# A decoder layer on one core: 32x32 products for the triangular solution, no work on zero states, and the output projection moved from the FFN stage into the delta stage behind the chunk's solution on TensorE

## The chip, the core and the metric

The kernel runs on one core of a Trainium2 chip. TensorE multiplies matrices, VectorE (DVE) and ScalarE (ACT) work on tiles, GpSimd (POOL) does too, and SyncE (SP) issues the DMAs. The metric is the device time of one execution in microseconds, lower is better. Everything is float32. A product of the program is two instructions for TensorE in this precision, which is why the profile counts 16 where the program has 8 heads.

## The reference, cut to what matters

```
# x: [4, 512, 256]; 8 heads of 128; 16 tiles of 128 rows, 4 per sequence
n = layernorm(x, ln1_w, ln1_b)
q = l2norm(silu(n @ Wq)); k = l2norm(silu(n @ Wk)); v = silu(n @ Wv)
beta = sigmoid(n @ Wb); alpha = sigmoid(n @ Wa)
# S starts at zero for each sequence and head
S = a_t * (S - b_t k_t (k_t S)) + b_t k_t v_t ;  o_t = q_t S      (512 steps)
x1 = x + o.reshape(b, t, H * V) @ Wo
h = layernorm(x1, ln2_w, ln2_b)
x2 = x1 + gelu(h @ W1 + b1) @ W2 + b2
x = layernorm(x + x2)
# then: auto-correlation attention against ctx (FFT, top 12 delays) with layernorm,
# and a mixture of 8 experts (top 1) with layernorm
```

The kernel does the recurrence in chunks of 128 rows. For each chunk and head it needs the inverse of a unit triangular 128x128 matrix; its four 32x32 diagonal blocks are inverted on VectorE, and the rest is put together from them by products.

## The kernel before

It runs as five blocks, one after the other, each with its own semaphores: projection, delta, FFN, attention, experts. An engine runs its instructions in the order written, so the order of the calls in each engine's function is the order of the work.

**Projection stage** (`project_stage`). For n = 0 to 15, with a lag of two chunks: TensorE makes six products of 512 columns (L511), transposes k of chunk n-2 (L536) between the third and fourth, and multiplies k by itself (`key_products`, L546) behind the sixth. ScalarE applies SiLU and makes squares; VectorE copies k_t out (L374), reduces the squares (L381) and multiplies k k^T with the decays into `a_t` (L395); GpSimd normalises q and k (`unit`, L414 and L416) and adds the mask (`far`, L421). SP stores q, k, v, k_t, `a_t` and the diagonal blocks. The inverse of the diagonal blocks (`solve_steps`, L119 and L122, 31 steps of two instructions for 128 blocks) is done for two groups of four chunks here, in three pieces each, in chunks 7 to 9 and 12 to 14, each piece behind the copy of k_t. The other two groups are done in the delta stage.

**Delta stage** (`delta_stage`). Per chunk, on TensorE: `k_state` (k times the state), `t64`, `q_state`, the transposes of the next q, `solve_rhs` (the chunk's solution y), `x32` and the k q products of the next chunk, `new_state`, `outputs`, and `t10`, `t32`, `x64` of the next chunk. `x32`, `t10`, `t32`, `x64` and `t64` build the triangular inverse `tinv_t` from its diagonal blocks; `x32` and `t32` use the whole array with operands that are mostly zero (`dsel`, and `y32`, which was set to zero once). VectorE: `right_side` (L952), `q_decayed` (L960), a first piece of solve steps, `attention` (L967), `states` (L974), a second piece. GpSimd: `state_decayed`, `k_weighted`, `k_decayed` for the next chunk, `far` for the one after. ScalarE copies out of PSUM and makes the exponentials. SP loads in two parts per chunk (`load_early`, `load_late`) and stores o. A sequence starts from a zero state because the factors of the chunk before it are set to zero (`keep`), so every chunk runs the same instructions.

**FFN stage** (`ffn_stage`). Per tile n TensorE does FFN1 (L1153), the output projection of tile n+2 (`attn`, L1135, with o loaded back), the transposes of z of tile n+1 (L1143) and FFN2 (L1163). VectorE does `after_ffn(n)` (total L1243, moments, output L1246) and `after_attn(n+2)` (x1 L1229, moments, z L1235, base L1236). Moments are four small VectorE instructions with a power on GpSimd in between.

## Time and profile before

| | us |
|---|---|
| runs shown, median of 3 | 1248.35 (1246.66 to 1249.27) |
| profiled execution, whole | 1251.58 |
| profiled execution, span of its instructions | 1249.8 |

The same execution by stage, busy time of each engine in us (the clock is the mean granted one, 1.00 being 2.4 GHz):

| stretch | stage | TensorE | VectorE | ScalarE | GpSimd | clock |
|---|---|---|---|---|---|---|
| 0 to 292 | projection | 243.40 | 167.26 | 160.10 | 151.57 | 0.94 |
| 292 to 621 | delta | 304.99 | 170.99 | 161.98 | 142.26 | 0.95 |
| 621 to 809 | FFN | 175.09 | 64.95 | 50.69 | 17.42 | 0.97 |
| 809 to 1250 | attention, experts | 347.74 | 232.51 | 101.50 | 100.86 | 0.89 |

A busy engine in such a table is one that has an instruction in hand. On TensorE the duration of an instruction overlaps the next one, so the time that a group of products costs is read from its start to the start of the next group.

### The profile page before, as it was taken

What the parts mean: (1) busy time and instruction counts of PE and PEld (TensorE: products, weight loads), DVE (VectorE), ACT (ScalarE), POOL (GpSimd) and SP (SyncE); (2) the same over time, 40 slices, a digit from 0 to 9 for tenths busy, and PEclk for the clock granted to TensorE, in tenths of its full rate; (3) what the DMA queues carried; (4) which work ended last, traced back from release to release, by engine and by line L of the source; (5) the groups of instructions that cost most, each with busy time, mean ns of one, the idle gap of its engine ahead of it and who ended that gap; (6) DMA issues with size and microseconds to landing.
All of it is one profiled execution on the core that took longest, in us unless ns stands there. A gap on an engine that the chain in (4) does not pass through costs nothing. (4 is left out here: it accounts for less than half of the span.)

```text
span 1249.8 us, 18897 instructions
## 1 busy us (share of the span) xinstructions
PE 1071.2 (86%) x6423; PEld 860.1 (69%) x6424; DVE 635.7 (51%) x1479; ACT 474.3 (38%) x1031; POOL 412.1 (33%) x270
## 2 busy tenths in 40 slices
PE   5999979861989999999789999778978633999996
PEld 5455545442989999999779999667757431767764
DVE  4334894961477498322323333227778540555554
ACT  4676656531544555555322222224414100122221
POOL 1476556552245445445101100134220113122222
PEclk9999989875989999999989999979989756999999
DMA  5367648457975876775111111094000083011110
GB/s 178 120 242 262 211 155 315 175 213 238 300 239 187 268 214 201 252 218 177 62 58 51 50 50 34 13 365 132 1 0 1 0 264 125 23 33 31 31 31 1
DMA packets 116633, 172.40 MB, mean 138 GB/s; under 512 B 61521, under 2 KB 83924, under 8 KB 114390
## 3 DMA queue, kind: packets, MB, share of 16 engines
q1 hardware_dynamic: 114694, 167.30, 40.4%
q0 software_dynamic: 1872, 4.22, 1.0%
q8 instruction: 41, 0.67, 0.2%
q14 instruction: 26, 0.21, 0.1%
HBM read 107.54 MB, written 64.86 MB: 138 GB/s over the span
## 5 line engine op out<-in xcount | busy, mean ns | idle before, releaser
L511 PE MATMUL pj_p<-pj_w_qkv,pj_n_t 128*128 128x512 f32 x384 | 177.5, 613 | 9.3 <-ACT pj_act L470 9.3
L511 PEld LDWEIGHTS pj_p<-pj_w_qkv,pj_n_t 128*128 128x128 f32 x384 | 72.8, 197 | 91.9 <-issue 78.8
L1963 PE MATMUL ex_h_ps<-expert_w,ex_x_t 128*128 x184 | 84.5, 603 | 1.5 <-issue 1.0
L1982 PE MATMUL ex_y_ps<-ex_w,ex_h_t 128*128 x368 | 83.3, 379 | 2.2 <-DVE ex_h_t L2138 2.2
L1020 POOL TENSOR_TENSOR dl_decay<-dl_gb,mask_far 128x1024 f32<-128x1024 f32 x16 | 37.9, 2370 | 141.1 <-DVE dl_attn_t L967 102.4
L470 ACT ACTIVATE pj_act<-pj_p 128x512 f32<-128x512 f32 x96 | 54.2, 595 | 61.4 <-PE pj_p L511 61.3
L1982 PEld LDWEIGHTS ex_y_ps<-ex_w,ex_h_t 128*128 128x128 f32 x368 | 68.2, 190 | 11.2 <-issue 2.9
L1270 POOL TENSOR_TENSOR ff_rstd<-ff_var,ff_half 128x1 f32<-128x1 f32 x32 | 17.3, 541 | 169.7 <-DVE ff_var L1215 169.7
L414 POOL TENSOR_TENSOR pj_rn<-pj_rn,pj_half 128x16 f32<-128x16 f32 x16 | 46.5, 2905 | 81.0 <-DVE pj_rn L386 80.6
L1135 PE MATMUL ff_at<-ffn_Wo,ff_o_t 128*128 128x256 f32 x256 | 60.7, 392 | 9.5 <-DMA ff_o_t<-o_dram 8.8
L2138 DVE TENSOR_SCALAR ex_h_t<-ex_ht,ex_b_now 128x128 f32<-128x128 f32 x184 | 49.7, 343 | 33.1 <-PE ex_ht L1974 30.1
L1194 ACT ACTIVATE ff_g_t<-ff_f,ffn_b 128x128 f32<-128x128 f32 x128 | 36.5, 368 | 77.6 <-PE ff_f L1153 77.6
L1153 PEld LDWEIGHTS ff_f<-ff_h_t,ffn_W 128*128 128x128 f32 x512 | 59.6, 192 | 1.9 <-ACT ff_h_t L1187 1.1
L1153 PE MATMUL ff_f<-ff_h_t,ffn_W 128*128 128x128 f32 x512 | 59.9, 275 | 0.9 <-ACT ff_h_t L1187 0.9
L1135 PEld LDWEIGHTS ff_at<-ffn_Wo,ff_o_t 128*128 128x128 f32 x256 | 49.1, 197 | 16.5 <-DMA ff_o_t<-o_dram 9.0
L1163 PE MATMUL ff_f<-ffn_W,ff_g_t 128*128 128x256 f32 x256 | 58.0, 380 | 1.2 <-ACT ff_g_t L1194 1.2
L2038 ACT ACTIVATE ex_row<-ex_x_in 128x258 f32<-128x258 f32 x23 | 9.6, 418 | 130.2 <-DVE ex_result L2155 130.2
L1963 PEld LDWEIGHTS ex_h_ps<-expert_w,ex_x_t 128*128 128x128 f32 x184 | 33.8, 194 | 36.1 <-issue 36.1
L416 POOL TENSOR_TENSOR pj_act<-pj_act,pj_rn 128x2048 f32<-128x2048 f32 x16 | 57.9, 3620 | 1.3
L2197 POOL TENSOR_TENSOR ex_rstd<-ex_var,ex_half 128x1 f32<-128x1 f32 x23 | 13.0, 567 | 129.2 <-DVE ex_var L2162 129.2
L381 DVE TENSOR_REDUCE pj_ss<-pj_sq 128x16 f32<-128x2048 f32 x16 | 36.5, 2282 | 32.8 <-ACT pj_sq L477 32.8
L1163 PEld LDWEIGHTS ff_f<-ffn_W,ff_g_t 128*128 128x128 f32 x256 | 47.4, 190 | 7.2 <-ACT ff_g_t L1194 1.4
(277 smaller groups left out, 2357.8 us busy)
## 6 DMA issues: line engine op xcount, KB each, us to landing
qkv_dram<-pj_act SPq DMA_DIRECT2D x16, 1536.0 KB, 5.8
pj_decay<-grow_dram SPq DMA_DIRECT2D x16, 512.0 KB, 4.5
kt_dram<-pj_k_t SPq DMA_DIRECT2D x16, 512.0 KB, 6.5
at_dram<-pj_a_t SPq DMA_DIRECT2D x16, 512.0 KB, 2.9
dl_gb<-grow_dram SPq DMA_DIRECT2D x16, 512.0 KB, 4.5
dl_k_t<-kt_dram SPq DMA_DIRECT2D x16, 512.0 KB, 5.5
dl_q_in<-qkv_dram SPq DMA_DIRECT2D x16, 512.0 KB, 6.3
dl_a_t<-at_dram SPq DMA_DIRECT2D x16, 512.0 KB, 6.9
```

The lines of the kernel that those rows point to most:

```text
L381: nc.vector.tensor_reduce(ss[:], sq[:].rearrange("p (h d) -> p h d", d=HD), AX, ALU.add).then_inc(ss_ready, 1)
L414: nc.gpsimd.tensor_tensor(rn[:, u, :], rn[:, u, :], half[:], ALU.pow).then_inc(pow_ready, 1)
L416: nc.gpsimd.tensor_tensor(qk, qk, rn[:, u, :].unsqueeze(2).broadcast_to([P, 2 * H, HD]), ALU.mult).then_inc(unit_ready, 1)
L470: nc.scalar.activation(act[:, n % SLOTS, j * 512:(j + 1) * 512], proj[(6 * n + c) % 4][:], ACT.Silu).then_inc(act_ready, 1)
L511: last = nc.tensor.matmul(proj[(6 * n + c) % 4][:], n_t[:, n, k, :], w_qkv[:, k, j * 512:(j + 1) * 512], start=(k == 0), stop=(k == KD - 1))
L1020: nc.gpsimd.tensor_tensor(decay[:], gb[n % 2][:], mask_far[:].unsqueeze(1).broadcast_to([P, H, P]), ALU.add).then_inc(far_ready, 1)
L1135: last = nc.tensor.matmul(ps_at[:], o_t[u][:, h, :], wo[:, h, :], start=(h == 0), stop=(h == H - 1))
L1153: last = nc.tensor.matmul(ps_f1[f // 4][:, f % 4, :], w1[:, k, f * P:(f + 1) * P], h_t[:, k, :], start=(k == 0), stop=(k == KD - 1), skip_ ...
L1163: last = nc.tensor.matmul(ps_f2[:], g_t[:, f, :], w2[:, f, :], start=(f == 0), stop=(f == FT - 1))
L1963: last = nc.tensor.matmul(ps_h[i][:], x_t[:, k, :], w1[:, ds(e, 1), k, i * 512:(i + 1) * 512].rearrange("p o f -> p (o f)"), start=(k == 0 ...
L1982: last = nc.tensor.matmul(ps_y[:], h_t[:, f, :], w2[:, ds(e, 1), f, :].rearrange("p o d -> p (o d)"), start=(f == 0), stop=(f == FT - 1))
L2138: V.tensor_scalar(h_t[:, 4 * i + f, :], ps_ht[i][:, f, :], b1_now[:, 4 * i + f:4 * i + f + 1], 0.0, ALU.add, ALU.max).then_inc(relu_ready, 1)
```

## The change

The triangular solution: `a_t` is no longer stored and loaded whole, but in the parts that are used (`a_top`, `a_low`, then `a01`, `a23`, `a64`); `x32` is two products of 32x32 per head, `t10` is part of `t32`, which is three of 32x32 per head. Zero states: the first chunk of a sequence leaves out `k_state`, `q_state`, `right_side`, `q_decayed`, `k_decayed` and `state_decayed` (its state is a copy), the last one leaves out `new_state`, `states` and the load and weighting of k; `keep` is gone. The output projection is `project(n - 1)` behind `solve_rhs(n)`, from a single `o_sb`, into the bank of the first four heads' outputs; `residual(n - 1)` on VectorE makes x1 and x + b2 + x1. `q_state(n)` moves behind the next chunk's k q products, `t32` ahead of `outputs`. The FFN stage has no projection, no store and load of o; its order on VectorE is now `before_ffn(n + 1)`, `after_ffn(n)`. The steps of the block solution in the projection stage lie in chunks 6 to 9 and 12 to 15, in three pieces per chunk; the stored solution of the second group goes out at n = 17. The FFN's weights, but Wo and b2, are loaded behind chunk 3's data. The delta stage's first loads wait for no memset.

```diff
@@ project_stage, VectorE
             for n in range(NT + LAG):
                 m = n - LAG
-                if n == 1:
-                    dve.wait_ge(eg_ready, 2)
...
+                solve_part(n, 0)
                 if m >= 0:
                     for g in range(NG):
...
                         nc.vector.tensor_copy(k_t[m % 2][:, g * GH:(g + 1) * GH, :], tk[g][:]).then_inc(kt_copied, 1)
-                solve_part(n)
+                solve_part(n, 1)
...
+                solve_part(n, 2)
                 if m >= 0:
...
-                        nc.vector.tensor_tensor(a_t[m % 2][:, g * GH:(g + 1) * GH, :], kk[g][:],
-                                                decay[m % DECAYS][:, g * GH:(g + 1) * GH, :], ALU.mult).then_inc(at_ready, 1)
-            dve.wait_ge(scalars_ready, 3)
+                        mine = slice(g * GH, (g + 1) * GH)
+                        nc.vector.tensor_tensor(a_top[m % 2][:, :, mine, :].rearrange("p b h i -> p h b i"),
...
+                        nc.vector.tensor_tensor(a_low[m % 2][:, mine, :], kk[g][:, :, LOW], decay[m % DECAYS][:, mine, LOW],
+                                                ALU.mult).then_inc(at_ready, 1)
@@ delta_stage, TensorE
                 for h in range(H):
-                    last = nc.tensor.matmul(l32[:, h, :, :], a_t[n % 2][:, h, :], dsel[n % 2][:, h, :, :],
+                    nc.tensor.matmul(l32[Q1, h, :], a01[n % 2][Q0, h, :], ltop[n % 2][Q0, h, Q0],
+                                     start=True, stop=True, skip_group_check=True)
+                    last = nc.tensor.matmul(l32[Q3, h, :], a23[n % 2][Q2, h, :], ltop[n % 2][Q2, h, Q0],
                                             start=True, stop=True, skip_group_check=True)
                 last.then_inc(x32_done, 1)
...
+            def t32(n):
+                pe.wait_ge(y32_ready, n + 1)
+                pe.wait_ge(tri_loaded[n % 2], 16 * NB * (n // 2 + 1))
+                diag = tinv_t[n % 2]
+                for h in range(H):
+                    nc.tensor.matmul(l32[Q1, h, :], diag[Q1, h, Q1], y32[Q1, h, :],
+                                     start=True, stop=True, skip_group_check=True)
+                    nc.tensor.matmul(l32[Q2, h, :], y32[Q3, h, :], diag[Q3, h, Q3],
+                                     start=True, stop=True, skip_group_check=True)
+                    last = nc.tensor.matmul(l32[Q0, h, :], y32[Q1, h, :], diag[Q1, h, Q1],
+                                            start=True, stop=True, skip_group_check=True)
+                last.then_inc(t32_done, 1)
...
+            def project(n):
+                if n == 0:
+                    pe.wait_ge(wo_loaded, 16)
+                pe.wait_ge(o_copied, 2 * n + 2)
+                for h in range(H):
+                    last = nc.tensor.matmul(at, o_sb[:, h, :], wo[:, h, :], start=(h == 0), stop=(h == H - 1),
+                                            skip_group_check=True)
+                last.then_inc(at_done, 1)
...
             for n in range(NT):
                 more = n + 1 < NT
-                k_state(n)
+                if not first(n):
+                    k_state(n)
                 t64(n)
-                q_state(n)
                 if more:
                     q_transposes(n + 1)
                 solve_rhs(n)
+                if n:
+                    project(n - 1)
                 if more:
                     x32(n + 1)
                     kq_products(n + 1)
-                new_state(n)
+                if not first(n):
+                    q_state(n)
+                if not final(n):
+                    new_state(n)
+                if more:
+                    t32(n + 1)
                 outputs(n)
                 if more:
-                    t10(n + 1)
-                    t32(n + 1)
                     x64(n + 1)
+            project(NT - 1)
@@ delta_stage, VectorE
+            def residual(n):
+
+                if n == 0:
+                    dve.wait_ge(b2_loaded, 16)
+                dve.wait_ge(at_done, n + 1)
+                nc.vector.tensor_tensor(x1_all[:, n, :], at, x_all[:, n, :], ALU.add).then_inc(x1_ready, 1)
+                dve.wait_ge(x1_ready, n + 1)
+                nc.vector.tensor_tensor(x_all[:, n, :], x_all[:, n, :], b2[:], ALU.add).then_inc(xb_ready, 1)
+                dve.wait_ge(xb_ready, n + 1)
+                nc.vector.tensor_tensor(x_all[:, n, :], x_all[:, n, :], x1_all[:, n, :], ALU.add).then_inc(base_ready, 1)
@@ ffn_stage
 TensorE
                 ffn1(n)
-                if has(n, 2):
-                    attn(n + 2, u)
                 if has(n, 1):
                     z_transposes(n + 1)
                 ffn2(n)
 VectorE
             def step(n, u):
+                if has(n, 1):
+                    before_ffn(n + 1)
                 after_ffn(n, u)
-                if has(n, 2):
-                    after_attn(n + 2, u)
```

How the instructions stand now, at three places. First TensorE in the delta stage, a chunk that is neither first nor last of its sequence. Before (`dl_l` are the small PSUM tiles of the triangular solution, `dl_u` the updates, `dl_q` q and k q, `dl_o` the outputs):

```order
L781 MATMUL dl_u<-dl_state,dl_kg_t 128x128 x8
L770 MATMUL dl_l<-dl_tinv_t,dl_y 64x64 x8
L802 MATMUL dl_o<-dl_qg_t,dl_state 128x128 x8
L721 MATMUL dl_q<-ident,dl_q_in 128x128 x8
L791 MATMUL dl_u<-dl_v_in,dl_tinv_t 128x128 x8
L738 MATMUL dl_l<-dl_dsel,dl_a_t 128x64 x8
L730 MATMUL dl_q<-dl_q_t,dl_k_t 128x128 x8
L811 MATMUL dl_u<-dl_y,dl_k_in 128x128 x8
L820 MATMUL dl_o<-dl_attn_t,dl_y 128x128 x8
L748 MATMUL dl_l<-dl_y,dl_tinv_t 32x32 x8
L755 MATMUL dl_l<-dl_tinv_t,dl_y 128x64 x8
L762 MATMUL dl_l<-dl_ltop,dl_a_t 64x64 x8
```

The same place now, from `k_state` on, down to the first products of the next chunk's `x32` (there are eight such pairs, then the k q products, and three 32x32 products per head in `t32`):

```order
L821 MATMUL dl_u<-dl_state,dl_kg_t 128x128 x8
L811 MATMUL dl_l<-dl_tinv_t,dl_y 64x64 x8
L755 MATMUL dl_q<-ident,dl_q_in 128x128 x8
L837 MATMUL dl_u<-dl_v_in,dl_tinv_t 128x128 x8
L884 MATMUL dl_o<-ffn_Wo,dl_o_sb 128x256 x8
L779 MATMUL dl_l<-dl_ltop,dl_a 32x32
L781 MATMUL dl_l<-dl_ltop,dl_a 32x32
```

`q_state` has left the place between `t64` and the transposes, the projection of the chunk before has come in behind the solution (L837), and the single wide `x32` is now a row of small products.

Second, VectorE in the projection stage around the first piece of the solution. Before, in chunks 6 and 7:

```order
L374 COPY pj_k_t<-pj_tk 128x512 x2
L381 TENSOR_REDUCE pj_ss<-pj_sq 128x16
L386 TENSOR_SCALAR pj_rn<-pj_ss 128x16
L395 TENSOR_TENSOR pj_a_t<-pj_kk,pj_decay 128x512 x2
L374 COPY pj_k_t<-pj_tk 128x512 x2
L340 MEMSET pj_upper 128x1024
```

Now, in chunk 6:

```order
L340 MEMSET pj_upper 128x1024
L344 MEMSET pj_upper 128x32
L118 TENSOR_TENSOR pj_outer<-pj_blocks,pj_upper 128x31
L121 TENSOR_TENSOR pj_upper<-pj_upper,pj_outer 128x31
L118 TENSOR_TENSOR pj_outer<-pj_blocks,pj_upper 128x60
L121 TENSOR_TENSOR pj_upper<-pj_upper,pj_outer 128x30x2
L371 COPY pj_k_t<-pj_tk 128x512 x2
L118 TENSOR_TENSOR pj_outer<-pj_blocks,pj_upper 128x87
```

The piece of the solution, and with it its wait for the loaded blocks, has moved from behind the copy of k_t to ahead of it.

Third, VectorE in the FFN stage, one tile of the steady part. Before:

```order
L1243 TENSOR_TENSOR ff_total<-ff_f,ff_base 128x256
L1211 BN_STATS ff_stats<-ff_total 128x6
L1213 BN_AGGR ff_mv<-ff_stats 128x2
L1215 TENSOR_SCALAR ff_var<-ff_mv 128x1
L1217 SCALAR_TENSOR_TENSOR ff_shift<-ff_mv,ff_rstd 128x1
L1246 TENSOR_SCALAR x_rows<-ff_total,ff_rstd,ff_shift 128x256
L1229 TENSOR_TENSOR ff_x<-ff_at,x_rows 128x256
L1211 BN_STATS ff_stats<-ff_x 128x6
```

Now:

```order
L1275 TENSOR_TENSOR ff_total<-ff_f,x_rows 128x256
L1251 BN_STATS ff_stats<-ff_total 128x6
L1253 BN_AGGR ff_mv<-ff_stats 128x2
L1255 TENSOR_SCALAR ff_var<-ff_mv 128x1
L1257 SCALAR_TENSOR_TENSOR ff_shift<-ff_mv,ff_rstd 128x1
L1278 TENSOR_SCALAR x_rows<-ff_total,ff_rstd,ff_shift 128x256
L1251 BN_STATS ff_stats<-x_all 128x6
```

The x1 sum (L1229) is gone from between the output and the next moments, and those moments now belong to tile n+1, counted from the FFN2 that comes next, where they belonged to a tile one further ahead.

## Rows read from the trace of the kernel before

**Rows 1.** Timeline, TensorE, delta stage, one chunk: start us, duration us, engine, line

```profile
591.60 2.05 PE L802 MATMUL dl_o<-dl_qg_t,dl_state 128*128 128x128 f32 x16
...
594.37 1.95 PE L791 MATMUL dl_u<-dl_v_in,dl_tinv_t 128*128 128x128 f32 x16
596.15 1.90 PE L738 MATMUL dl_l<-dl_dsel,dl_a_t 128*128 128x64 f32 x16
597.88 2.00 PE L730 MATMUL dl_q<-dl_q_t,dl_k_t 128*128 128x128 f32 x16
599.73 1.95 PE L811 MATMUL dl_u<-dl_y,dl_k_in 128*128 128x128 f32 x16
601.51 1.95 PE L820 MATMUL dl_o<-dl_attn_t,dl_y 128*128 128x128 f32 x16
603.39 0.69 PE L748 MATMUL dl_l<-dl_y,dl_tinv_t 32*32 32x32 f32 x16
604.01 2.00 PE L755 MATMUL dl_l<-dl_tinv_t,dl_y 128*128 128x64 f32 x16
605.94 1.14 PE L762 MATMUL dl_l<-dl_ltop,dl_a_t 64*64 64x64 f32 x16
607.01 2.05 PE L781 MATMUL dl_u<-dl_state,dl_kg_t 128*128 128x128 f32 x16
608.99 1.14 PE L770 MATMUL dl_l<-dl_tinv_t,dl_y 64*64 64x64 f32 x16
```

**Rows 2.** Waits, TensorE, 306 to 620: us in total, times, longest

```profile
PE dl_u L791 <- DVE dl_v_in L952: 6.1, 4, 4.7
```

**Rows 3.** Timeline, FFN stage; in brackets the idle time before and its releaser

```profile
695.33 3.63 PE L1135 MATMUL ff_at<-ffn_Wo,ff_o_t 128*128 128x256 f32 x16
698.80 0.38 PE L1143 MATMUL ff_z_ps<-ident,ff_z 128*128 128x128 f32 x2
...
788.19 3.73 PE L1153 MATMUL ff_f<-ff_h_t,ffn_W 128*128 128x128 f32 x32
...
791.14 0.42 DVE L1229 TENSOR_TENSOR ff_x<-ff_at,x_rows 128x256 f32<-128x256 f32 x1
...
791.97 1.14 ACT L1194 ACTIVATE ff_g_t<-ff_f,ffn_b 128x128 f32<-128x128 f32 x4 [0.64 <-PE ff_f L1153]
...
793.82 0.44 PE L1143 MATMUL ff_z_ps<-ident,ff_z 128*128 128x128 f32 x2 [1.89 <-DVE ff_z L1235]
...
797.55 3.73 PE L1153 MATMUL ff_f<-ff_h_t,ffn_W 128*128 128x128 f32 x32
```

**Rows 4.** Timeline, projection stage, TensorE and VectorE, selected

```profile
109.77 5.32 PE L511 MATMUL pj_p<-pj_w_qkv,pj_n_t 128*128 128x512 f32 x12
...
122.73 5.32 PE L511 MATMUL pj_p<-pj_w_qkv,pj_n_t 128*128 128x512 f32 x12
...
144.30 3.70 DVE L119 TENSOR_TENSOR pj_outer<-pj_blocks,pj_upper 128x240 f32<-128x240 f32 x1
...
208.03 1.95 PE L546 MATMUL pj_kk<-pj_k_t 128*128 128x128 f32 x16
...
210.54 0.91 DVE L340 MEMSET pj_upper<- 128x1024 f32 x1 [6.61 <-DMA solved_dram<-pj_lower]
...
236.85 6.41 PE L511 MATMUL pj_p<-pj_w_qkv,pj_n_t 128*128 128x512 f32 x8 [4.21 <-ACT pj_act L470]
...
244.88 5.32 PE L511 MATMUL pj_p<-pj_w_qkv,pj_n_t 128*128 128x512 f32 x12
```

**Rows 5.** Costliest groups, the page: count, busy us, mean ns, idle before

```profile
L1020 POOL TENSOR_TENSOR dl_decay<-dl_gb,mask_far 128x1024 f32<-128x1024 f32 x16 | 37.9, 2370 | 141.1 <-DVE dl_attn_t L967 102.4
```

**Rows 6.** Timeline, from the delta stage's end to the first FFN1

```profile
615.71 1.95 PE L820 MATMUL dl_o<-dl_attn_t,dl_y 128*128 128x128 f32 x16
...
633.19 0.43 DVE L1211 BATCH_NORM_STATS2 ff_stats<-ff_x 128x6 f32<-128x256 f32 x1
...
638.11 3.84 PE L1153 MATMUL ff_f<-ff_h_t,ffn_W 128*128 128x128 f32 x32 [0.90 <-ACT ff_h_t L1187]
```

More of the change, by code:

```diff
@@ L165, in project_stage @@
         k_t = [sb(f"k_t{u}", [P, H, P]) for u in range(2)]
-        a_t = [sb(f"a_t{u}", [P, H, P]) for u in range(2)]
+        a_top = [sb(f"a_top{u}", [P, 2, H, BS]) for u in range(2)]
+        a_low = [sb(f"a_low{u}", [P, H, P // 2]) for u in range(2)]
         solve = solve_tiles(sb)
@@ L565, in _, with delta_stage, first, final @@
                     key_products(m)
-def delta_stage(nc, a, ident, scalars, mask_far, ffn_weights, scratch, o_dram):
-    qkv_dram, grow_dram, kt_dram, at_dram, blocks_dram, solved_dram = (
-        scratch[c] for c in ("qkv", "grow", "kt", "at", "blocks", "solved"))
+def delta_stage(nc, a, ident, x_rows, x1_all, scalars, mask_far, ffn_weights, scratch):
+    qkv_dram, grow_dram, kt_dram, at32_dram, at64_dram, blocks_dram, solved_dram = (
+        scratch[c] for c in ("qkv", "grow", "kt", "at32", "at64", "blocks", "solved"))
+    x_all = x_rows[:, :, 0:D]
+    wo, b2 = ffn_weights["Wo"], ffn_weights["b2"]
+    def first(n):
+        return n % CB == 0
+    def final(n):
+        return n % CB == CB - 1
+    def later(n):
+        return n - (n + CB - 1) // CB
+    def passing(n):
+        return n - n // CB
+    def inner(n):
+        return later(n) - n // CB
+    def key_loads(n):
+        return sum(not final(m) for m in range(n % 2, n + 1, 2))
     with ExitStack() as ctx:
@@ L907, in o_copies @@
             def o_copies(n):
+                if n:
+                    act.wait_ge(at_done, n)
                 for g in range(NG):
[L909 to L911 removed]
                     act.wait_ge(o_done, 2 * n + g + 1)
[L913 to L915 removed]
+                    copy(o_sb[:, heads(g), :], ob[g][:], o_copied)
             q_copies(0)
[L917 removed]
+            y32_copy(0)
             decays(0, 0)
             decays(0, 1)
[L920 removed]
             lt32_copies(0)
[L922 removed]
             for n in range(NT):
                 more = n + 1 < NT
[L925 removed]
+                y64_copy(n)
+                if more and not first(n + 1):
                     exp_rows(n + 1)
@@ L999, in _ @@
                 more = n + 1 < NT
-                right_side(n)
-                if more:
+                if not first(n):
+                    right_side(n)
+                if more and not first(n + 1):
                     q_decayed(n + 1)
+                if n:
+                    residual(n - 1)
                 solve_part(n, 0)
@@ L1005, in _ @@
                     attention(n + 1)
-                states(n)
+                if not final(n):
+                    states(n)
                 solve_part(n, 1)
+            residual(NT - 1)
         @block.gpsimd
@@ L1045, in _ @@
             far(0)
-            k_decayed(0)
             for n in range(NT):
-                state_decayed(n)
+                if not first(n) and not final(n):
+                    state_decayed(n)
                 lower_part(n)
@@ L1051, in _ @@
                     far(1)
-                k_weighted(n)
-                if n + 1 < NT:
+                if not final(n):
+                    k_weighted(n)
+                if n + 1 < NT and not first(n + 1):
                     k_decayed(n + 1)
@@ L1072, in ffn_stage @@
         g_t = sb("g_t", [P, FT, P])
-        base = [sb(f"base{u}", [P, D]) for u in range(2)]
         total = sb("total", [P, D])
@@ L1111, in has @@
             return not isinstance(n, int) or n + k < NT
-        @block.sync
-        def _(sp):
-            def load(n, u):
-                row = n * P if isinstance(n, int) else sp.snap(n * P)
-                if not (isinstance(n, int) and n < 2):
-                    sp.wait_ge(attn_done, n - 1)
-                sp.dma_start(o_t[u][:], o_dram[ds(row, P), :].rearrange("p (h t) -> p h t", h=H)).then_inc(o_loaded[u], 16)
-            load(0, 0)
-            load(1, 1)
-            with sp.Fori(1, NT // 2) as j:
-                load(2 * j, 0)
-                load(2 * j + 1, 1)
         @block.tensor
         def _(pe):
-            def attn(n, u):
-                pe.wait_ge(o_loaded[u], 16 * (n // 2 + 1) if isinstance(n, int) else 8 * n + (16 if u == 0 else 8))
-                if not (isinstance(n, int) and n == 0):
-                    pe.wait_ge(x1_ready, n)
-                for h in range(H):
-                    last = nc.tensor.matmul(ps_at[:], o_t[u][:, h, :], wo[:, h, :], start=(h == 0), stop=(h == H - 1))
-                last.then_inc(attn_done, 1)
             def z_transposes(n):
```

397 lines of the change are left out of this document (187 added, 210 removed).

## The prediction

> **What bounds the kernel now.** I read the busy table by stage first, then TensorE's timeline of one chunk of the delta stage, its waits, the same for one tile of the FFN stage, and VectorE beside both.
>
> In the delta stage one late chunk [rows 1] shows TensorE's product groups start to start with no gap; the reader is to take the difference of two starts as the price of a group, not the duration printed. Over the stage TensorE waits for VectorE only 6.1 us in all, 4.7 of it in one place [rows 2], where VectorE was busy with steps of the block solution. So there TensorE's issue time is the bound, and every product that leaves or comes counts in full, except where VectorE holds a chunk up.
>
> In the FFN stage TensorE is also the bound, but closely followed: the last full tile, which has no projection between FFN1 and FFN2 to cover it, waited 1.89 us for z [rows 3]. In the projection stage TensorE bounds the plain chunks (12.96 us, 109.77 to 122.73) and VectorE those with solve steps: from 122.73 to 244.88 lie eight chunks, 122.15 us for 103.7, so 18.4 us are lost [rows 4].
>
> **Products that go from the delta stage.** Prices from rows 1, in us: 16 instructions of the full array (8 heads, two each) take 1.78 to 1.89; `x32` 1.73, `t10` 0.62, `t32` 1.93. `k_state` I take at 1.98 where a small product follows it and `q_state` at 1.9.
> - First chunk of each of four sequences: `k_state` and `q_state` go, 4 x 3.9 = 15.5.
> - Last chunk of each: `new_state` goes, 4 x 1.8 = 7.1.
> - The small products: 16 x (1.73 + 0.62 + 1.93) = 68.5 go. In their place stand 16 + 24 products of 32x32 per chunk, 80 instructions. The only 32x32 products of the trace are those of `t10`: 0.62 / 16 = 39 ns each; the 64x64 ones take 1.07 / 16 = 67 ns [rows 1]. I take 39, the same shape: 3.10 per chunk, 49.6 in all. I add 0.15 per chunk, 2.4, since a large product group is slower by 0.1 to 0.2 when a small one follows it (1.88 and 1.93 against 1.78) and there are more such changes. Gain 16.5. Ends for this term: a quarter of the 128-column price, 28 ns, would give 14 us more; 67 ns is rival 2.
>
> Sum removed: 39 us. The VectorE wait of before, 4.7 us with the slow clock behind it, goes too since that piece of the solution is shorter: TensorE's granted clock falls to its lower level (1.2 GHz) after such waits and the products behind one of 4.21 us took 6.41 us for eight where twelve take 5.3 [rows 4]. I take 6.1 + 4 = 10 back. The front of the stage gains 2 more: q is transposed when q alone has landed.
>
> **What comes into it.** The projection, sixteen instructions of 256 columns, took 3.47 a tile in the FFN stage (695.33 to 698.80) [rows 3]. Fifteen of them lie inside the loop: 52 us, and since TensorE is the bound nothing hides them. Each waits for the o copies of the chunk before, which are long done. Behind it on TensorE stand `x32` and the k q products, 3.1 us, and only then `q_state`, which needs VectorE's first residual sum (0.42 us): covered.
> On VectorE `residual` waits for the projection with the solve steps queued behind it, about 3.6 us idle per chunk. In the plain chunks nobody misses it. In solve chunks VectorE is then late at `right_side` of the next chunk, because `right_side` is now needed earlier (`q_state` no longer stands between `k_state` and the solution) and because steps that work only in SBUF get stuck while GpSimd works: a step of 0.4 us took 3.70 [rows 4]. Behind `states` come up to four GpSimd instructions (2.37 us the longest, [rows 5]) of which each holds one step. Eight step instructions then end some 10 us after `states`, wanted after 8: about 2 us of wait in each of four places (chunks 1, 2, 6, 9; elsewhere the next chunk needs no `right_side` or GpSimd has less to do), 8 us; bounds 0 and 4 x 4.7. In first chunks `t64` follows `x64` at once and meets the y64 copy, 3 x 0.8; the last chunk 0.9: 3.3 together.
> Delta stage: -39 - 10 - 2 + 52 + 8 + 3.3 = **+12**; bounds -10 and +23, rival 2 aside.
>
> **Hand-over.** From the last `outputs` (615.71) to the first FFN1 product (638.11) it is 22.4 us [rows 6]: a store of o, its load, two projections at the lower clock. Now: outputs 1.9, copies 0.95, the last projection 3.7, residual 1.5, block change 1, then from the moments (633.19) to FFN1 4.9 as before: 14.0. **-8.5**; bounds -11 and -6.
>
> **FFN stage.** From the first FFN1 (638.11) to the last (797.55) there are 15 tiles of 10.63 us [rows 3, 6]. The projection's 3.47 goes, but not the time: VectorE now goes, for each tile, total(n-1), output(n-1), moments(n+1), z(n+1), and TensorE puts the transposes of z(n+1) ahead of FFN2(n). It is a closed loop of those and FFN2. The tile without a projection shows it: 788.19 to 797.55 is 9.36 us with 1.89 of wait for z [rows 3]. The x1 sum in it (791.14, 0.45 with its gap) has moved out: 8.9. I add 0.2 for operands that are now addressed by the loop's index and for the loop's end, which comes to lie on this chain; the trace shows neither, bounds 0 and 0.6. 15 x (10.63 - 9.1) = **-23**; bounds -26 and -17. What is late next is GELU: its second half ends at 793.11 (791.97 + 1.14), 0.7 before z. The idle share is small enough that I leave the clock at its upper level: after waits of 1.89 us the next products ran at full rate.
>
> **Projection stage.** The mask copy and three small scalar instructions go (below 1 us). Each chunk's `a_t` is now made by four VectorE instructions of 256 elements instead of two of 512, about +0.4 us, and SP issues eight stores instead of six, +0.9. The solution is spread over chunks 6 to 9 and 12 to 15 in twelve pieces. That looks like relief, but each first piece stands ahead of the copy of k_t, on which TensorE waits. In chunk 12 it waits for the stored solution, as now (6.61 us, to 210.54) [rows 4], but before k_t instead of behind it, and the stores are issued about 1.2 us later: the wait ends near 211.8, then come the memsets (1.1), two steps (1.0) and half the copy (0.7), 214.6, where TensorE had begun its k k products at 208.03: about 7 us of wait. In chunk 6 it waits the same way for the blocks to land: about 2 us. In the other six VectorE has 5.9 us of own work, 7 of steps and two steps stuck behind GpSimd for up to 3.7 and 2.4: 16 us against TensorE's 13. Sum about 12 us in the first group and 13 in the second, 7 more than the 18.4 of before. At the end only 3 of the 7 are left, since GpSimd no longer copies the solution ahead of the last normalisation; but the last stored solution now goes out behind everything and lands some 5 later. +8. In return the delta stage's first load no longer waits for memsets (-4). **+4**; bounds -18, if all the loss of before vanished, and +12.
>
> **Sum.** 4 + 12 - 8.5 - 23 = -15.5, from the profiled execution's 1251.6 us to 1236. That execution is 3.2 above the median of the runs, so the runs should show **1233**. The last two stages are untouched.
>
> **Rivals.**
> 1. The 32x32 products overlap. Neighbours lie in different rows of the array (rows 0 to 31 and 64 to 95 in `x32`). If every second one costs nothing, 80 instructions take 1.55 us per chunk, 25 us less in all: **1208**. Against it speaks that the trace has no pair of that kind, and `t10` at 39 ns is above what its columns would take from the 128-column price. The Trainium skill (TensorE: Matmul & The Clock Gate, section on packing small matmuls) says such products run concurrently, some 4 ns apart; by that rule this rival would be the forecast, and no row here shows it. Chance 0.13.
> 2. Slower. Changing the place in the array between neighbours costs a refill, so that each of the 80 instructions costs like a 64x64 one, 67 ns [rows 1]: 28 ns x 80 x 16 = 36 us, **1269**. It decides from 51 ns on (15.5 us over 1280 instructions). For it: groups are slower where the shape changes. Against it: `t32` starts straight behind `t10` without a gap. Chance 0.13.
> 3. The spread solution works as drawn up: VectorE's slack hides the pieces and the projection stage gains 14 instead of losing 4: **1215**. For it: VectorE idles in plain chunks; against it the three waits named. Chance 0.14.
> 4. The waits for VectorE in the delta stage bring the slow clock each time, 4 x 3 us, and GELU and z together hold the FFN tile at 9.6: about 1253 less what is uncertain, **1250**. Chance 0.12.
> 5. The edit does not do what it says in one part: z is late by the full wait and the FFN stage keeps 10.6 us a tile. Then 1233 + 23 = **1256**. The 9.36 us tile excludes nearly all of it. Chance 0.04.
>
> **How the numbers follow.** The forecast's own neighbourhood (1220 to 1245) holds 0.44, the rivals 0.13, 0.13, 0.14, 0.12, 0.04. The range leaves out most of rival 2 and the outer part of rival 1: 1207 to 1257. A measurement of this kernel tells about 0.2% from no change (1245.9 to 1250.8). Faster: 0.44 + 0.27 and part of rival 4, 0.72; same 0.08; slower 0.20.
>
> **What would show it.** `x32` should take 1.2 us and `t32` 1.9; inner delta chunks about 21 us, first ones 17.7, last ones 19. FFN tiles should come every 9.1 us with TensorE waiting for z, and the wait before the k k products in chunk 12 should be 5 to 8 us. Wrong would be the whole picture if TensorE in the delta stage waited for the projection's o copies, or if the FFN tiles came every 7.3 us.

## The result, and the profile after

| | before | after |
|---|---|---|
| median of the runs on one chip, us | 1248.76 (4 runs, 1246.66 to 1249.27) | 1206.09 (4 runs, 1204.91 to 1208.46) |
| ratio, 95% interval | | 0.9664 (0.9645 to 0.9683) |
| span of the profiled execution | 1249.8 | 1203.1 |

The change gains 42.7 us where 15.5 were forecast: 1206.1 lies 27 us below the forecast of 1233 and 1 us below the range. The marks between the stages divide the difference of the two profiled executions:

| stretch, by the same marks | before | after | difference | forecast |
|---|---|---|---|---|
| start to the first load of the delta stage | 296.19 | 297.36 | +1.2 | +4 |
| from there to the last `outputs` | 319.52 | 308.34 | -11.2 | +12 |
| to the first FFN1 | 22.40 | 12.44 | -10.0 | -8.5 |
| first FFN1 to the last one | 159.44 | 136.13 | -23.3 | -23 |
| to the end (last FFN2, attention, experts) | 452.3 | 448.8 | -3.4 | 0 |
| sum | | | -46.7 | -15.5 |

The last line is not a gain of the change: in the profiled executions of this study the stretch from the last FFN2 to the end, whose code no version touches, takes between 443 and 450 us. So most of the miss, 23 of 27 us, lies in the delta stage. Its timeline on TensorE, one chunk that is neither first nor last of its sequence (columns as in [rows 1]; each x1 row is one 32x32 instruction, 32 of them in `x32`, four shown):

```profile
506.80 1.95 PE L837 MATMUL dl_u<-dl_v_in,dl_tinv_t 128*128 128x128 f32 x16
508.59 3.62 PE L884 MATMUL dl_o<-ffn_Wo,dl_o_sb 128*128 128x256 f32 x16
512.14 0.21 PE L779 MATMUL dl_l<-dl_ltop,dl_a 32*32 32x32 f32 x1
512.14 0.21 PE L781 MATMUL dl_l<-dl_ltop,dl_a 32*32 32x32 f32 x1
512.19 0.19 PE L779 MATMUL dl_l<-dl_ltop,dl_a 32*32 32x32 f32 x1
512.20 0.19 PE L781 MATMUL dl_l<-dl_ltop,dl_a 32*32 32x32 f32 x1
...
512.76 2.05 PE L767 MATMUL dl_q<-dl_q_t,dl_k_t 128*128 128x128 f32 x16
514.65 1.95 PE L854 MATMUL dl_o<-dl_qg_t,dl_state 128*128 128x128 f32 x16
516.44 1.95 PE L863 MATMUL dl_u<-dl_y,dl_k_in 128*128 128x128 f32 x16
518.95 2.05 PE L875 MATMUL dl_o<-dl_attn_t,dl_y 128*128 128x128 f32 x16
520.93 1.14 PE L801 MATMUL dl_l<-dl_ltop,dl_a 64*64 64x64 f32 x16
522.00 2.05 PE L821 MATMUL dl_u<-dl_state,dl_kg_t 128*128 128x128 f32 x16
523.98 1.14 PE L811 MATMUL dl_l<-dl_tinv_t,dl_y 64*64 64x64 f32 x16
525.05 1.09 PE L755 MATMUL dl_q<-ident,dl_q_in 128*128 128x128 f32 x8
```

From 508.59 to 512.76 projection and `x32` take 4.17 us; the projection alone took 3.47 [rows 3], so `x32` costs 0.70, 0.62 of it from its first instruction on. The products of one pair (L779 and L781) lie at different places of the array, a place being the 32 rows and 32 columns of it that a product uses; they start within 0.01 us of each other. From 516.44 to 518.95 `new_state` and `t32` take 2.51; `new_state` alone was 1.78 [rows 1], so `t32` costs 0.73. Together 1.43 us a chunk, where the forecast had 3.25 and the old forms, `t10` included, took 4.28. The chunk takes 19.18 (506.80 to 525.98), where the forecast said about 21.

TensorE's waits, 306 to 620 (the same view as [rows 2]):

```profile
PE dl_u L837 <- DVE dl_v_in L1010: 7.6, 2, 4.3
...
PE dl_l L811 <- ACT dl_y L920: 2.7, 4, 0.7
```

and one of the two long ones in the timeline:

```profile
356.27 3.48 PE L837 MATMUL dl_u<-dl_v_in,dl_tinv_t 128*128 128x128 f32 x16 [4.30 <-DVE dl_v_in L1010]
359.59 1.68 PE L884 MATMUL dl_o<-ffn_Wo,dl_o_sb 128*128 128x256 f32 x7
```

Behind the wait the solution takes 3.32 us (356.27 to 359.59) for 1.79. The granted clock is 0.50 from 356 to 358 us, that is 1.2 GHz, and 1.00 again from 360 on: the slow clock of the forecast's rival 4 is there too. (The last row counts only those of its 16 instructions that lie before the end of the view.) VectorE ahead of it:

```profile
345.48 1.67 DVE L118 TENSOR_TENSOR dl_outer<-dl_blocks,dl_upper 128x247 f32<-128x247 f32 x1
347.18 2.00 DVE L121 TENSOR_TENSOR dl_upper<-dl_upper,dl_outer 128x247 f32<-128x247 f32 x1
349.21 2.00 DVE L118 TENSOR_TENSOR dl_outer<-dl_blocks,dl_upper 128x252 f32<-128x252 f32 x1
351.24 2.45 DVE L121 TENSOR_TENSOR dl_upper<-dl_upper,dl_outer 128x252 f32<-128x252 f32 x1
353.73 0.42 DVE L118 TENSOR_TENSOR dl_outer<-dl_blocks,dl_upper 128x255 f32<-128x255 f32 x1
```

Four step instructions of 0.42 us take 1.7 to 2.5 each, as forecast: GpSimd has an instruction in hand from 344.51 to 353.4, and the next step (353.73) takes 0.42 again. `right_side` begins at 355.45, when all eight are through.

In the FFN stage (columns as in [rows 3]):

```profile
696.61 0.43 PE L1187 MATMUL ff_z_ps<-ident,ff_z 128*128 128x128 f32 x2 [1.57 <-DVE ff_z L1269]
700.36 3.73 PE L1197 MATMUL ff_f<-ff_h_t,ffn_W 128*128 128x128 f32 x32
...
704.13 1.14 ACT L1234 ACTIVATE ff_g_t<-ff_f,ffn_b 128x128 f32<-128x128 f32 x4 [0.64 <-PE ff_f L1197]
...
705.58 0.43 PE L1187 MATMUL ff_z_ps<-ident,ff_z 128*128 128x128 f32 x2 [1.48 <-DVE ff_z L1269]
```

A tile takes 9.07 us on average and TensorE waits about 1.5 for z in all but the first and the last, as forecast.

In the projection stage TensorE's waits for the copy of k_t, and the one in chunk 12 that the forecast named:

```profile
PE pj_kk L548 <- DVE pj_k_t L371: 27.4, 8, 6.7
```

```profile
207.15 5.32 PE L513 MATMUL pj_p<-pj_w_qkv,pj_n_t 128*128 128x512 f32 x12
219.20 3.76 PE L548 MATMUL pj_kk<-pj_k_t 128*128 128x128 f32 x16 [6.74 <-DVE pj_k_t L371]
```

### The profile page after: what moved, and what is told of

Its sections match the earlier page's. It is cut to its first block and busy times, and to the rows that moved or that the text cites. A ratio compares the mean times of both kernels' runs of the same rounds, so it can differ in the third digit from the quotient of the medians.

```text
span 1203.1 us, 19375 instructions
## 1 busy us (share of the span) xinstructions
PE 1003.5 (83%) x6743; PEld 788.1 (66%) x6744; DVE 612.0 (51%) x1498; ACT 459.1 (38%) x1007; POOL 379.2 (32%) x252
## 5 line engine op out<-in xcount | busy, mean ns | idle before, releaser
L513 PE MATMUL pj_p<-pj_w_qkv,pj_n_t 128*128 128x512 f32 x384 | 173.1, 601 | 1.3 <-ACT pj_act L472 1.3
L2010 PEld LDWEIGHTS ex_y_ps<-ex_w,ex_h_t 128*128 128x128 f32 x368 | 68.2, 190 | 11.2 <-issue 2.9
L548 PE MATMUL pj_kk<-pj_k_t 128*128 128x128 f32 x256 | 37.8, 309 | 27.4 <-DVE pj_k_t L371 27.4
L548 PEld LDWEIGHTS pj_kk<-pj_k_t 128*128 128x128 f32 x256 | 35.6, 220 | 37.4 <-DVE pj_k_t L371 34.6
L884 PE MATMUL dl_o<-ffn_Wo,dl_o_sb 128*128 128x256 f32 x256 | 59.2, 385 | 0.7 <-ACT dl_o_sb L920 0.7
```

The lines of the kernel that those rows point to most:

```text
L513: last = nc.tensor.matmul(proj[(6 * n + c) % 4][:], n_t[:, n, k, :], w_qkv[:, k, j * 512:(j + 1) * 512], start=(k == 0), stop=(k == KD - 1))
L548: last = nc.tensor.matmul(kk[g][:, h, :], k_t[m % 2][:, hh, :], k_t[m % 2][:, hh, :], start=True, stop=True, skip_group_check=True)
L884: last = nc.tensor.matmul(at, o_sb[:, h, :], wo[:, h, :], start=(h == 0), stop=(h == H - 1), skip_group_check=True)
L2010: last = nc.tensor.matmul(ps_y[:], h_t[:, f, :], w2[:, ds(e, 1), f, :].rearrange("p o d -> p (o d)"), start=(f == 0), stop=(f == FT - 1))
```

## The experiments

**1. What sets the price of a 32x32 product.** One kernel with other arrangements in single chunks. `by_head` is the order of the change: for each head one product at every place. `by_place` does all eight heads at one place, then all eight at the next.

```diff
+def arranged(n, parts):
+    by_head = [(f, h) for h in range(H) for f in parts]
+    by_place = [(f, h) for f in parts for h in range(H)]
+    return {10: by_place, 11: by_head * 2, 13: [p for p in by_head for _ in range(2)],
+            14: [p for p in by_place for _ in range(2)], 15: by_head * 3}.get(n, by_head)
```

> The changed kernel, with the 32x32 products of x32 and t32 issued in other orders or more than once in five chunks (the same values are written again, nothing is left out): chunk 10 by place (all eight heads of one place in the array, then the next place), chunk 11 the whole row twice, chunk 13 every product twice in succession, chunk 14 by place and every product twice, chunk 15 the whole row three times. Price of a row is read between the starts of its neighbours: projection and x32 together took 4.17 us, new_state and t32 2.51, so x32 about 0.7 (32 instructions) and t32 about 0.73 (48). Theory A (products at different places of the array overlap, those at one place do not and cost the 39 ns of t10 before): chunk 10 has x32 1.25 and t32 1.9; chunk 11 adds 0.7 and 0.73; chunk 13 has x32 2.5 and t32 3.7, or half of that if a repeated one overlaps with the other place. Theory B (a 32x32 instruction costs 15 to 22 ns in any order, and the 39 ns of t10 were a fixed cost of a short group): chunk 10 as chunk 9, every doubling adds 0.5 to 0.73, tripling twice that. The prediction's price (39 ns everywhere) would make chunk 9 itself 1.25 and 1.9, which the trace of after has already shown wrong.

Timeline of TensorE, chunk 10's `x32` and `t32` (by place), then `x32` of chunk 11 (whole row twice) and of chunk 14 (by place, each twice):

```profile
493.50 1.09 PE L787 MATMUL dl_l<-dl_ltop,dl_a 32*32 32x32 f32 x32
494.53 2.05 PE L767 MATMUL dl_q<-dl_q_t,dl_k_t 128*128 128x128 f32 x16
...
498.20 1.95 PE L866 MATMUL dl_u<-dl_y,dl_k_in 128*128 128x128 f32 x16
500.08 0.59 PE L798 MATMUL dl_l<-dl_y,dl_tinv_t 32*32 32x32 f32 x13
...
501.51 2.05 PE L878 MATMUL dl_o<-dl_attn_t,dl_y 128*128 128x128 f32 x16
```

```profile
513.88 1.20 PE L787 MATMUL dl_l<-dl_ltop,dl_a 32*32 32x32 f32 x64
515.01 2.05 PE L767 MATMUL dl_q<-dl_q_t,dl_k_t 128*128 128x128 f32 x16
...
570.35 2.11 PE L787 MATMUL dl_l<-dl_ltop,dl_a 32*32 32x32 f32 x64
572.38 2.05 PE L767 MATMUL dl_q<-dl_q_t,dl_k_t 128*128 128x128 f32 x16
```

The kernel ran once (1218.8 us) and is read for its trace. From the first small product to the next large group, in us:

| chunk | order | `x32`: instructions, us | `t32`: instructions, us |
|---|---|---|---|
| 9 | by head | 32, 0.62 | 48, 0.63 |
| 10 | by place | 32, 1.03 | 48, 1.43 |
| 11 | by head, twice | 64, 1.13 | 96, 1.14 |
| 13 | each twice in succession | 64, 1.15 | 96, 1.18 |
| 14 | by place, each twice | 64, 2.03 | 96, 2.95 |
| 15 | by head, three times | 96, 1.63 | 144, 1.64 |

Theory A holds. At one place the price is 31 ns an instruction ((2.03 - 1.03) / 32, (2.95 - 1.43) / 48 = 32). With two places in alternation it is 16 ns ((1.13 - 0.62) / 32), with three 10.6 ((1.14 - 0.63) / 48): the same 31 ns, divided by the number of places. Products of different places overlap fully where the places alternate, and such a row costs what its busiest place costs, plus about 0.12 us. By place, 16 instructions at each, every further place adds 0.4 us to the 0.62 of `t10` (1.03 for two places, 1.43 for three). What keeps one place for 31 ns no run shows. Chunk 13 came at the low end: repeating each product (four instructions in a row at one place) does not end the overlap.

**2. The order by place in every chunk**, timed. The edit, written out:

```diff
-for h in range(H):
-    matmul(l32[Q1, h, :], ...); matmul(l32[Q3, h, :], ...)
+for h in range(H):
+    matmul(l32[Q1, h, :], ...)
+for h in range(H):
+    matmul(l32[Q3, h, :], ...)        # t32 likewise, place by place
```

> The changed kernel with the 32x32 products of every chunk issued by place: the eight heads at one place of the array, then the eight at the next. Nothing else differs. Theory A (only products at different places overlap): 32 instructions at 39 ns in place of 0.7 us and 48 in place of 0.73, 1.7 us a chunk, 27 us in all: 1233. Theory B (the order does not matter): 1206, within 2.

Measured 1227.96 (1227.47 to 1228.48), ratio to before 0.9842 (0.9812 to 0.9873). So the order of 80 small instructions alone is worth 21.9 us (from the table: 1.21 x 16 = 19). With every product at the one-place price the change comes out 5 us below the forecast of 1233, within its neighbourhood.

**3. The small products alone, in the kernel before.**

```diff
-matmul(l32[:, h, :, :], a_t[:, h, :], dsel[:, h, :, :])
+matmul(l32[Q1, h, 0, :], a_t[Q0, h, Q1], dsel[Q0, h, 0, :])
+matmul(l32[Q3, h, 1, :], a_t[Q2, h, Q3], dsel[Q2, h, 1, :])
-matmul(l32[:, h, :, :], y32[:, h, :], diag[:, h, 1:NB:2, :])
+matmul(l32[Q0, h, 0, :], y32[Q1, h, Q0], diag[Q1, h, 1, :])
+matmul(l32[Q2, h, 1, :], y32[Q3, h, Q2], diag[Q3, h, 3, :])
```

> The kernel before with one part of the change alone: x32 and t32 are made of 32x32 products (16 instructions and 16, for each of two places), t10, the loads, the zero states and the projection stay as they were. Removed per chunk 1.73 + 1.93 us. With the price that the trace of after shows (0.7 for x32, about 0.5 for a t32 of 32 instructions) 2.45 us a chunk go, 39 us in all: about 1210 if TensorE stays the bound, and somewhat more than that where VectorE's right side is then late (two chunks, up to 4 us each). With the prediction's 39 ns a product: 64 instructions are 2.5 us, 1.16 a chunk go, 18.6 in all: 1230.

Measured 1226.95 (1226.32 to 1227.93), ratio 0.9838 (0.9807 to 0.9869): -20, half of the 39 that were expected. The time alone would suit the 1230 of the old price of 39 ns better; the trace decides between them. The undisturbed chunk did get shorter as expected, 16.16 us for 18.46 (TensorE's timeline):

```profile
365.52 3.75 PE L795 MATMUL dl_u<-dl_v_in,dl_tinv_t 128*128 128x128 f32 x16 [4.44 <-DVE dl_v_in L956]
...
403.50 1.95 PE L795 MATMUL dl_u<-dl_v_in,dl_tinv_t 128*128 128x128 f32 x16
419.66 1.95 PE L795 MATMUL dl_u<-dl_v_in,dl_tinv_t 128*128 128x128 f32 x16
437.69 2.02 PE L795 MATMUL dl_u<-dl_v_in,dl_tinv_t 128*128 128x128 f32 x16 [1.71 <-DVE dl_v_in L956]
```

That is 2.3 x 15 = 35 us, twice what 39 ns a product would give. But most of the chunks in which VectorE has solve steps take 18 to 22.7, and TensorE's waits for the right side grew (from 6.1 us [rows 2]); a second wait for a load came in as well:

```profile
PE dl_q L721 <- DMA dl_ltop<-solved_dram: 31.0, 2, 26.2
PE dl_u L795 <- DVE dl_v_in L956: 11.3, 5, 4.4
```

```profile
341.06 1.97 PE L721 MATMUL dl_q<-ident,dl_q_in 128*128 128x128 f32 x8 [4.74 <-DMA dl_ltop<-solved_dram]
```

**4. The same without VectorE's solve steps**, to see whether they took the rest. This kernel leaves out the inversion of the diagonal blocks of chunks 8 to 15; three semaphore waits that counted the steps are changed with it.

```diff
-solve_steps(nc.vector, solve, step_done, done, lo, hi)      # delta stage
```

> The kernel before with 32x32 products for x32 and t32, as in the run of that part alone, and without the 62 steps of the block solution in the delta stage: the blocks of chunks 8 to 15 are left at the identity, so that part of the computation is left out; stores, loads and the copy to the lower part stay. That part alone gained 20 us where its products, 2.3 us shorter per chunk (16.16 for 18.46), should have given 35. Theory V (the rest was lost to VectorE: its solve steps are late at the next right side, since a shorter TensorE chunk leaves them less time): the chunks that took 18 to 22.7 us come to 16.2, 25 us: 1202. Rival W (the waits come from GpSimd, from the loads or from the slow clock, whatever VectorE has to do): above 1218.

Measured 1207.59 (1206.31 to 1209.66), ratio 0.9679 (0.9647 to 0.9710): -19.4 against experiment 3. From the second solution (343.24) to the third it is 16.88 us, then 16.16 for every chunk but the last, and the wait for the right side is gone from the list:

```profile
343.24 2.62 PE L795 MATMUL dl_u<-dl_v_in,dl_tinv_t 128*128 128x128 f32 x16
360.12 1.95 PE L795 MATMUL dl_u<-dl_v_in,dl_tinv_t 128*128 128x128 f32 x16
376.28 1.95 PE L795 MATMUL dl_u<-dl_v_in,dl_tinv_t 128*128 128x128 f32 x16
```

Theory V holds for the waits for the right side: with the steps they go. Of the 25 us expected, the 5.7 of the first chunk stay, where TensorE waits 4.7 us for a load and not for VectorE; in experiment 3 it is the row at 341.06. But the 19.4 us are not all gain that VectorE had taken away, since the steps cost something in the kernel before too. Solutions 1 and 9 stand there at

```profile
342.92 2.05 PE L791 MATMUL dl_u<-dl_v_in,dl_tinv_t 128*128 128x128 f32 x16 [0.36 <-ACT dl_tinv_t L852]
...
502.07 1.95 PE L791 MATMUL dl_u<-dl_v_in,dl_tinv_t 128*128 128x128 f32 x16
```

so the eight chunks between take 159.2 us, 11.5 above eight undisturbed ones. In experiment 3 they take 149.3 us (342.86 to 492.20), 20.1 above. So of the 35 us VectorE's steps took about 9 more than before, with a share in it for the slow clock that the load's wait leaves behind (granted clock 0.50 from 341 to 346 us), and the load in the first chunk took 5 (21.9 us where it was 19.0 before, and should have become 16.7). In the full change part of the projection falls into VectorE's time (below).

**5 to 8. One wait of the changed kernel at a time.** FFN stage, z one tile further ahead:

```diff
-if has(n, 1): before_ffn(n + 1)
+if has(n, 2): before_ffn(n + 2)
 after_ffn(n, u)
```

> The changed kernel; in the FFN stage VectorE makes z one tile further ahead: before_ffn(n + 2), then after_ffn(n). Nothing else differs. If the closed loop of FFN2, total, output, moments and z sets the 9.07 us of a tile, as the prediction has it, the wait for z (1.5 us, 15 times) goes and GELU is next: the first tile of the stage, which did not wait for z, waited 1.0 for GELU, the last one 1.23. A tile is then FFN1 3.46 + transposes 0.28 + wait 1.0 + FFN2 3.45 = 8.3 to 8.5: 14 x 0.6 to 0.75, -8.5 to -10.5: 1196 to 1197.5. If instead GELU or the issue of the loop sets it, 1206.

FFN stage, also the products in another order (g_t doubled, before_ffn(n + 3)):

```diff
-ffn1(n); z_transposes(n + 1); ffn2(n)
+ffn1(n + 1); z_transposes(n + 2); ffn2(n)
```

> The changed kernel; in the FFN stage VectorE makes z two tiles further ahead, and TensorE does FFN1(n + 1) ahead of FFN2(n), with two buffers for GELU's results. Neither z nor GELU is waited for, so TensorE's own time is left: 3.46 + 0.28 + 3.45 = 7.2 us a tile if its clock holds, 15 x 1.87 = -28: 1178. The rival: VectorE's and GpSimd's chain of two sets of moments per tile (some 5.5 us of latency) or ScalarE's GELUs (3.1 with the copies) does not bind, but the loop's own issue adds 0.5 a tile: 1186.

Projection stage, the first piece of the solution behind the copy:

```diff
-solve_part(n, 0)
 ... tensor_copy(k_t[...], tk[g][:])
+solve_part(n, 0)
 solve_part(n, 1)
```

> The changed kernel; in the projection stage the first piece of the solution in each chunk stands behind the copy of k_t, not ahead of it. TensorE's waits for the copy there are 27.4 us in eight chunks. Theory P (as in the prediction, the place ahead of the copy makes the waits, with the wait for the blocks and the stored solution inside it): 3.5 and 6.7 us go, the others are halved since steps held up by GpSimd stay: -10 to -14, about 1194. Rival Q (VectorE has too much work in these chunks, so the loss only moves to the copy of the next chunk or to a_t): within 3 of 1206.

Delta stage, the second piece of the solve steps later:

```diff
 right_side(n)
+if n: solve_part(n - 1, 1)
 ...
 states(n)
-solve_part(n, 1)
```

> The changed kernel; in the delta stage the second piece of the solve steps moves from behind states to behind the next chunk's right_side, where VectorE has 2.2 us without work and GpSimd is nearly through. Theory: the waits for the right side (4.3 and 3.3 us) and the slow products behind them (2 x 1.6) go, 11 us; the four steps moved, 3.4 us against 2.2 of idle time, delay q_decayed, which TensorE wants only behind the projection: covered. 1195. Rival: the steps delay q_decayed and with it residual and the next piece, and TensorE waits for the kq products instead: 1203 to 1210.

| | median (lowest to highest) | against 1206.1 | ratio to before, interval |
|---|---|---|---|
| z ahead | 1201.67 (1195.7 to 1205.01) | -4.4 | 0.9620 (0.9587 to 0.9654) |
| FFN1(n + 1) ahead of FFN2(n) | 1185.80 (1182.62 to 1191.51) | -20.3 | 0.9501 (0.9474 to 0.9527) |
| copy of k_t first | 1196.00 (1193.9 to 1196.86) | -10.1 | 0.9587 (0.9562 to 0.9611) |
| solve steps later | 1194.44 (1193.51 to 1198.29) | -11.7 | 0.9576 (0.9553 to 0.9598) |

The z loop was the bound of the FFN stage: with z ahead TensorE waits for GELU instead, 1.0 us in place of 1.5 (first fence), a tile of 8.53, and the stretch from the first FFN1 to the last is 6.2 us shorter in the profiled executions. The runs show 4.4, about half of the 8.5 to 10.5 expected, and the spread of that version (9 us) is wider than the gain. With the products reordered there is no wait (second fence), 7.24 us a tile.

```profile
709.33 3.73 PE L1197 MATMUL ff_f<-ff_h_t,ffn_W 128*128 128x128 f32 x32
712.90 0.38 PE L1187 MATMUL ff_z_ps<-ident,ff_z 128*128 128x128 f32 x2
714.30 3.72 PE L1207 MATMUL ff_f<-ffn_W,ff_g_t 128*128 128x256 f32 x16 [1.01 <-ACT ff_g_t L1234]
```

```profile
666.30 3.73 PE L1197 MATMUL ff_f<-ff_h_t,ffn_W 128*128 128x128 f32 x32
...
670.09 3.62 PE L1207 MATMUL ff_f<-ffn_W,ff_g_t 128*128 128x256 f32 x16
673.55 3.73 PE L1197 MATMUL ff_f<-ff_h_t,ffn_W 128*128 128x128 f32 x32
```

In that version the stage (first FFN1 to last FFN2) is 24.0 shorter, 27 (15 x 1.83) less 3 for the filling of the pipeline, while the untouched stages behind it took 450 in its profile against 444. The projection stage confirms theory P in the main: the first load of the delta stage comes at 287.19 for 297.36, and TensorE's waits for the copy fall from 27.4 to 15.9:

```profile
PE pj_kk L548 <- DVE pj_k_t L370: 15.9, 6, 10.2
```

What is left is mostly one wait of 10.2 us, near the end of the stage (5.4 us in the changed kernel), so a part of the loss has moved, as rival Q has it. VectorE waits 9.5 us for the stored solution, until 209.26, and from there to that copy of k_t (263.85) it works without a gap; how much of the 10.2 us comes from the stored solution no run shows. With the later solve steps the wait for the right side is gone from TensorE's list; a wait of 1.2 us for q_decayed has come in.

**9. The projection ahead of the solution**, the other order of the two.

```diff
-solve_rhs(n)
 if n: project(n - 1)
+solve_rhs(n)
```

> The changed kernel with the projection of the chunk before placed ahead of the chunk's solution (solve_rhs) on TensorE, not behind it. VectorE gets 3.5 us more for the right side: the waits of 4.3 and 3.3 us shrink to 0.8 and 0, the slow products behind them go (3.3): -10, 1196. Against it: nothing but x32 (0.6) is left between the solution and the kq products and q_state, so new_state waits for ScalarE's copies of y (two of 0.6), and the projection itself could wait for the copies of o: up to 1 us in each of 15 chunks, which would bring it back to 1206 or above.

Measured 1192.21 (1190.03 to 1194.24), ratio 0.9545 (0.9515 to 0.9576): -13.9. Of 7.6 us of waits 0.9 are left, without the slow clock behind them (granted clock 1.00 from 353 to 360 us), and the new state does not wait for the copies of y:

```profile
350.91 3.62 PE L884 MATMUL dl_o<-ffn_Wo,dl_o_sb 128*128 128x256 f32 x16
355.43 2.02 PE L837 MATMUL dl_u<-dl_v_in,dl_tinv_t 128*128 128x128 f32 x16 [0.90 <-DVE dl_v_in L1010]
```

**10 to 12. Together.**

> The changed kernel with three of the edits tried alone: the FFN stage with FFN1(n + 1) ahead of FFN2(n) and z two tiles further ahead (-20.3 alone), the copy of k_t ahead of the first piece of the solution in the projection stage (-10.1 alone), the second piece of the solve steps in the delta stage behind the next right side (-11.7 alone). They lie in three stages, which follow each other: if they add up, 1206.1 - 42.1 = 1164. If each had only moved when the slow clock comes: 1170 to 1180.

> The changed kernel with the FFN and projection-stage edits of the combined version, and in the delta stage the projection ahead of the solution instead of the later solve steps: alone this gained 13.9 where the later steps gained 11.7. If they add up: 1206.1 - 20.3 - 10.1 - 13.9 = 1162, so 2 below the combined version; what the two differ by is less than the spread of the runs, and 1160 to 1168 would say that they are the same.

> The same with both delta-stage edits: the projection ahead of the solution and the solve steps behind the right side. If both remove the same waits (theory), nothing adds: 1160 to 1168. If the first still loses where VectorE is late and the second mends that, 1158. Rival: q_decayed, pushed back by the steps, is now wanted earlier (the projection no longer stands between solution and kq products), 2 to 3 us of wait in up to eight chunks: 1172 or more.

| FFN and projection-stage edits, with | median (lowest to highest) | ratio, interval |
|---|---|---|
| solve steps later | 1165.26 (1161.68 to 1169.21) | 0.9334 (0.9295 to 0.9373) |
| projection ahead of the solution | 1162.51 (1160.56 to 1165.13) | 0.9316 (0.9289 to 0.9343) |
| both | 1163.82 (1160.30 to 1167.74) | 0.9338 (0.9311 to 0.9364) |

The edits of different stages add up (1164 and 1162 were expected), since the stages follow each other. The three versions cannot be told apart: the two edits of the delta stage remove the same waits. With the later steps a wait for q_decayed of 2.1 to 2.6 us has come in, once. All three beat both kernels, by 7% and 3.5%.

## Why the prediction was wrong

**The step that failed** is the price of the 32x32 products, "0.62 / 16 = 39 ns each ... I take 39, the same shape". The shape was the same, the arrangement was not: the eight products of `t10` all lie at one place of the array, those of `x32` and `t32` alternate between two and three, and there they overlap. Term by term, per chunk: forecast 3.25 us; the same products by place 2.63 (4.57 for projection and `x32`, 3.31 for `new_state` and `t32` in experiment 2, less 3.47 and 1.78); by head 1.43. So 0.62 x 16 = 9.9 us of the miss come from dividing a short group's time by 16, which charged its fixed part to each product (39 for 31 ns), and 1.20 x 16 = 19.2 from the overlap. Together 29: the term gained 45.6 and not 16.5.

Rival 1 named this mechanism and priced it at 1208 and a chance of 0.13; the kernel came at 1206. The Trainium skill (TensorE: Matmul & The Clock Gate, on packing small matmuls) says that such products run concurrently; experiment 1 agrees. The rate of a long row in this kernel is 31 ns divided by the places in use. The Trainium skill's 4 ns between neighbours can only be compared with the starts of partners, which lie within 0.01 us; it is not the rate of a row that comes back to the same places. What spoke against the rival was only that the trace had no such pair. That was absence of evidence, and a rule whose condition the diff plainly met deserved more than 0.13. The range stopped at 1207 because it cut into this rival. That its price came within 2 us is in part luck: it counts 25 of the 29 us, and the other steps' errors nearly cancel.

**The other steps**, in the order of the forecast:
- Removed products (-15.5 and -7.1): right. The last chunk of a sequence and the first of the next take 16.16 and 17.39 us for 19.18 each, 4.8 less together, 5.5 without the 0.68 us of wait for ScalarE in them (5.7 forecast). Inner chunks take 19.18 where 18.46 - 4.28 + 1.43 + 3.47 make 19.08.
- Waits for VectorE in the delta stage (8 us in four places): 7.6 in two. The solve chunks behave as described, with steps held up by GpSimd. Not counted was the slow clock behind both waits, 1.5 and 1.7 us more; it was given to rival 4. With the 29 us the delta stage should have come to -17 and came to -11.2. Of these 6 us the two waits with their slow clock explain 3, the smaller waits of TensorE (5.6 us for the 3.3 forecast) 2; about 1 stays without a name.
- The projection in the loop (52): right, 3.47 each with nothing else in it. That nothing hides it held in the undisturbed chunks alone. From solution 1 to solution 9, where VectorE has its steps, experiment 3 takes 149.3 us, 20.1 above undisturbed chunks, and the changed kernel 155.1, which is 11.3 above (8 x 19.18 less 2 x 4.8 for the zero states). By this count some 9 us of the projection's time fell into VectorE's. That is argued from two kernels that differ in more than the projection; no run has the change without it.
- Hand-over (-8.5): -10.0. FFN (-23): -23.3, tile 9.07 for 9.1, wait for z as described. Experiments 5 and 6 confirm the loop and the order in which the waits come up (z, then GELU).
- Projection stage (+4): +1.2. The wait of "about 7" was 6.74, though later than drawn up: VectorE's wait for the stored solution ended at 216.46 and not at 211.8, and TensorE was about as late itself. The stage's loss of 27.4 is above the 25 forecast, while the slow products behind the waits for ScalarE [rows 4] did not come back. Rival 3 (the pieces are hidden) is false, and experiment 7 shows that the place ahead of the copy cost 10.
- Rival 2 (67 ns) is excluded by experiment 1: a change of place does not cost, it saves.

## What to carry to other kernels

Small products belong in an order that alternates between places of the array: issue them head by head, not place by place, and price such a row by its busiest place (here 31 ns an instruction of 32x32 in float32). A price taken from a short group of equal products holds a fixed part, and holds for products at one place only. When TensorE's work in a loop shrinks, list what the other engines and the loads do in that loop before counting the gain: of 35 us in experiment 3 about 9 went to VectorE's steps and 5 to a load that was not there yet. Where TensorE waits anyway, work that is moved in can cost less than its time; experiment 9 shows it for the two long waits.
